# Attention with an FP4 feed-forward block: another way to normalise the last batch's second half of heads

## The chip, the cores and the metric

The kernel runs on one core of a Trainium2 chip. The metric is the device time of the whole launch in microseconds (us); the kernel before takes 1032.02 us, the median of three runs (1031.75 to 1033.77). A lower number is better.

## The reference, cut to what matters

One transformer block over x of shape 16 x 512 x 128 (16 batches, 512 tokens, 128 channels), all in fp32. Attention has 16 heads of 8 channels, four key/value groups.

```
xn = layernorm(x)
q, k = rope(xn @ Wq.T + bq), rope(xn @ Wk.T + bk);  v = xn @ Wv.T + bv
probs = softmax(q k^T / sqrt(8))          # over the 512 source tokens
context = probs @ v
attn = context @ Wo.T + bo
ffn = fp4_linear(silu(fp4_linear(xn, w_gate)) * fp4_linear(xn, w_up), w_down)
out = x + attn + ffn
```

fp4_linear rounds both of its operands to FP4 in blocks of 16. What matters for this case is the division inside the softmax: the kernel multiplies exponentials with V first and divides the context by the sums of the exponentials afterwards.

## The kernel before, in words

The instruction order on each engine is written out by hand. A loop index i runs from -2 to 16; in step i the engines work on batch i's scores (stage C), on its feed-forward (F), on the projections of the batches after it (A, B), and on the output of batch i-1 (O). Step 16 has stage O alone: it is the end of the last batch, number 15. Inside a step, each engine walks 32 slots n.

For each batch PE (TensorE) makes the scores twice: as `sc` (L562), of which DVE (VectorE) takes row maxima (L821), and transposed as `scT` (L575), of which ACT (ScalarE) takes exponentials into `probs` (L690). For the last 16 slots of the last batch the transposed scores go to the `sc` banks instead. PE multiplies `probs` with V into `cps` (`context`, L587). `cps` has 128 partitions: it holds one half of the heads (gp = 0), then the other (gp = 1). V carries a column of ones, so that in every group of 16 partitions of `cps` eight hold a context and one of the others holds the head's sum of exponentials for each of the 512 tokens.

From there the sums go this way, for both halves together:

- DVE copies `cps` to `craw[:, gp]` (`copy_context`, L879), and POOL (GpSimd) clears the partitions that aren't context in `cm[:, gp]` (`mask_context`, L1075).
- SP issues a transfer of the eight rows of sums to `dsum`, 64 elements wide on 64 partitions per half (`gather_sums`, L355).
- DVE inverts all of `dsum` to `drec` (`invert_sums`, L922). It is one instruction for the two halves, so it waits for both gathers.
- SP stores `drec` in DRAM (`d_scr`, L434, two transfers), and then loads each row of inverses eight times over into `rep` (L437).
- POOL adds the two masked halves into `ctxn` (L1081) and multiplies by `rep` (L1084, `divide_context`).

For the feed-forward, POOL and DVE round the hidden values `hh` (`hidden_scales`, `hidden_magic`, `rounding_h`: L887, L892, L772, L776, L1028 to L1036). PE turns `hh` in three chunks (unit "hT", L537, four transposes each) into the PSUM bank `misc`, and ACT copies each chunk to `hT` (L678). All three use `misc`, so a chunk's transposes wait for the copy of the chunk before. Then PE does 24 matmuls with the down weights (`down`, L551, eight per chunk in the profile's count) into `misc`, and adds the output projection of `ctxn` (unit "out", L542, eight more in that count). DVE adds x (L856) and SP stores the result (L458).

What SP does is one queue in program order, with waits between. In step i = 15 its last items are the gather of the first half's sums of batch 15, the last row of maxima, and the store of batch 14's output; in step 16, the gather of the second half, the two stores of `drec`, the load of `rep`, and the output's store.

Of the kernel before, what the change touches and what calls it, by code (L numbers as in the profile page):

```python
# [128 lines left out]
def block_kernel(nc, x, wqT, wqrT, wkkT, wvT, woT, bq2, bk2, bv_rows, bo_row, ctx_rows, w_ffn,  # L129
                 rope_q, rope_k, eye, q_scr, k_scr, d_scr, out):  # L130
    ctx = ExitStack()
    with ctx:
# [62 lines left out]
        drec = sb("drec", [P, 64])  # L195
        rep = sb("rep", [P, S])
        ctxn = sb("ctxn", [P, S])

        xmag = sb("xmag", [P, S])
        xst = sb("xst", [P, 4, S // QB])  # L200
# [64 lines left out]
        s_ctxn = sem("context_ready")  # L265
        s_cm = sem("context_masked")
        s_cmerge = sem("context_merged")
        s_xam = sem("x_blockmax")
        s_xs = sem("x_scale")
        s_xr = sem("x_rscale")  # L270
# [37 lines left out]
        def in_sc(b, e):  # L308

            return last_batch(b) and e >= 2 * (LAST_SCORES + 2)  # L310

        def transposed(b, e):

# [48 lines left out]
        def _(sp):  # L362
# [38 lines left out]
            def body(i, par, st):  # L401
                if "S" in st:
                    for j in range(3):
                        store_k(0, j)
                    for g in range(KV):
                        store_q(0, g)
                    for g in range(KV):
                        load_q(0, 0, g)
                    return
                if i == -1:  # L410
                    for half in range(2):
                        sp.wait_ge(s_k[half], 3 * 16)
                    for j in range(3):
                        store_k(1, j)
                    load_max(0, 0, 0)
                    for g in range(KV):
                        sp.wait_ge(s_q[g], 16)
                        store_q(1, g)
                    return
                if "B" in st:  # L420
                    load_q(i + 1, 1 - par, 0)
                    sp.wait_ge(s_kw, 3 * 16 * (i + 2))
                    load_k(sp, i + 1, 1 - par, 0)
                if "O" in st:
                    gather_sums(sp, i - 1, 1)
                if "B" in st:
                    load_q(i + 1, 1 - par, 1)
                if "C" in st:
                    load_max(i, par, 1)
                if "O" in st:  # L430
                    sp.wait_ge(s_drec, i)
                    gate(sp, s_rep, 16 * (i - 1))
                    for gp in range(2):
                        sp.dma_start(d_scr[:, gp, :], drec[64 * gp:64 * gp + 64, :]).then_inc(s_dw, 16)  # L434
                    sp.wait_ge(s_dw, 2 * 16 * i)
                    gate(sp, s_ctxn, i - 1)
                    sp.dma_start(rep[:, :], repeated(d_scr, 0, 16, S, S, HD)).then_inc(s_rep, 16)  # L437
                if "B" in st:
                    load_q(i + 1, 1 - par, 2)
                    load_k(sp, i + 1, 1 - par, 1)  # L440
                    load_q(i + 1, 1 - par, 3)
                if "C" in st:
                    load_max(i, par, 2)
                if "A" in st:
                    for half in range(2):
                        gate(sp, s_k[half], 3 * 16 * (i + 2))
                    for j in range(3):
                        store_k(i + 2, j)
                if "C" in st:
                    gather_sums(sp, i, 0)  # L450
                    load_max(i, par, 3)
                if "A" in st:
                    for g in range(KV):
                        gate(sp, s_q[g], 16 * (i + 2))
                        store_q(i + 2, g)
                if "O" in st:
                    sp.wait_ge(taken["out"], i)
                    sp.dma_start(out[i - 1], ob[:, :]).then_inc(s_out, 16)  # L458
                if "B" in st:
                    load_max(i + 1, 1 - par, 0)  # L460
# [10 lines left out]
        def _(pe):  # L471
# [14 lines left out]
            def unit(u, par):  # L486
# [45 lines left out]
                if kind == "hT":  # L532
                    if k == 0:
                        pe.wait_ge(s_hq, 2 * b + 2)
                    r, n = FCH[k]
                    for t in range(TT):
                        last = nc.tensor.transpose(misc[0:n, t * P:t * P + P], hh[:, par, t, r:r + n],  # L537
                                                   ident[:, :])
                    return last
                pe.wait_ge(s_ctxn, b + 1)  # L540
                for t in range(TT):
# [36 lines left out]
            def context(b, par, m):  # L578
# [11 lines left out]
                                            tile_position=(0, 32 * j))  # L590
                last.then_inc(s_pv, 1)

            def body(i, par, st):
                us = units(i, st)
                prev = before(i)
                if "C" in st and "O" not in st:
# [30 lines left out]
        def _(act):  # L627
# [25 lines left out]
            def take(u):  # L653
                kind, b, k = u
                act.wait_ge(ready[kind], nth(u))
                if kind == "mT":

                    if k == 0:
                        gate(act, s_m[KV - 1], 16 * b)
                    else:  # L660
                        act.wait_ge(s_m[k - 1], 16 * (b + 1))
                    nc.scalar.copy(mrow[:, :], misc_b[0:3 * GH * TT, 0:P]).then_inc(taken[kind], 1)  # L662
                elif kind == "xnT":
                    gate(act, ready["v"], b)
                    nc.scalar.copy(xnT[:, :], misc[:, :]).then_inc(taken[kind], 1)  # L665
                elif kind == "xqT":
                    gate(act, ready["up"], TT * b)
                    nc.scalar.copy(xqT[:, :], misc[:, :]).then_inc(taken[kind], 1)
                elif kind == "gate":
                    gate(act, s_u, TT * b + k - 1)  # L670
                    nc.scalar.copy(gs[:, k % 2, :], misc[:, 0:FF]).then_inc(taken[kind], 1)
                elif kind == "up":
                    gate(act, s_h, TT * b + k - 1)
                    nc.scalar.mul(up[:, k % 2, :], misc[:, 0:FF], 0.5).then_inc(taken[kind], 1)
                elif kind == "hT":
                    gate(act, ready["out"], b)
                    n = FCH[k][1]
                    nc.scalar.copy(hT[0:n, k, :], misc[0:n, :]).then_inc(taken[kind], 1)  # L678

            def squash(u):  # L680
                kind, b, k = u
# [33 lines left out]
        def _(dve):  # L715
# [158 lines left out]
            def copy_context(b, gp):  # L874
# [3 lines left out]
                    gate(dve, s_dsum, 16 * 2 * b)  # L878
                nc.vector.tensor_copy(craw[:, gp, :], cps[:, :]).then_inc(s_ctx, 1)  # L879

            def hidden_scales(b, half, par):
                n = 2 * FF // QB
                a, r = slice(n * half, n * half + n), slice(2 * half, 2 * half + 2)
# [40 lines left out]
            def body(i, par, st):  # L924
                us = units(i, st)
                for n in range(SLOTS):
# [31 lines left out]
                        root_step(ROOT_SLOTS.index(n))  # L958
                    if n == 2 and "A" in st and i != -1:
                        normalise(i + 2, par)  # L960
                    if n == 5 and "O" in st:
                        invert_sums(i - 1)
                    if "B" in st:
                        if n == 6:
                            input_scales(i + 1, 1 - par)
# [2 lines left out]
                    if "F" in st:  # L968
                        if n in (12, 22):
                            hidden_scales(i, n // 16, par)  # L970
                        if n in (14, 26):
                            hidden_magic(i, n // 26, par)

            iterate(dve, body, prepare)

# [2 lines left out]
        def _(pool):  # L978
# [107 lines left out]
            def body(i, par, st):  # L1086
# [23 lines left out]
                    rounding_h(i, 0, par)  # L1110
                if "C" in st:
                    split_max(i, 3)
                if "O" in st:
                    divide_context(i - 1)
                if "C" in st:
                    mask_context(i, 0)
# [8 lines left out]
                    split_max(i + 1, 0)  # L1125
                if "F" in st:
                    rounding_h(i, 1, par)

            def scale_weights():

# [96 lines left out]
```

## Time and profile before

| | |
|---|---|
| median of three runs | 1032.02 us |
| range of the three | 1031.75 to 1033.77 us |
| the profiled execution's own time | 1033.36 us |
| its span, first to last instruction | 1031.5 us |
| mean granted TensorE clock in the span | 0.985 of full speed |
| busy PE / DVE / ACT / POOL | 998.0 / 863.2 / 700.6 / 604.2 us |

The profile is of one execution. Its time is 1.9 us above its span, and 1.3 us above the median. All moments below are in us from the start of the span. "PEclk" is the granted clock of TensorE: 1.00 is 2.4 GHz, 0.50 is 1.2 GHz. PE's matmul records overlap one another, since matmuls are pipelined; an fp32 matmul or transpose is counted as the passes that the profile shows.

### The profile page before, as it was taken

Reading aid. Unit: us, or ns where it says so; the run is one execution under the profiler, and the core shown is the slowest. Engines: PE = TensorE matmul, PEld = TensorE weight load, DVE = VectorE, ACT = ScalarE, POOL = GpSimd, SP = SyncE. Lnnn points to the kernel's source line nnn. Section 1 sums busy time; section 2 is a strip of 40 time slices with the busy share of each in tenths; the row PEclk is TensorE's granted clock in tenths of the full one; section 3 lists DMA queues with packets and bytes.
Section 4 is the critical chain, followed back from the end, with each engine's and each line's share of the span. In section 5 each row is a group of like instructions: output and inputs, shape, how many; then the busy total and the mean of one; then the engine's idle time right before and its main releaser. Section 6 shows DMA issues by size and latency. Waiting matters only on the chain.

```text
span 1031.5 us, 16932 instructions
## 1 busy us (share of the span) xinstructions
PE 998.0 (97%) x5705; PEld 385.9 (37%) x5705; DVE 863.2 (84%) x1232; ACT 700.6 (68%) x1371; POOL 604.2 (59%) x907
## 2 busy tenths in 40 slices
PE   3899999999999999999999999999999999999997
PEld 2333334343433434333343433434343343434334
DVE  7889988989988797988979798897888879788861
ACT  1176776767777676767767677676767767677783
POOL 5647384574837647484664738557483764746253
PEclk9689999999999999999999999999999999999998
DMA  5420101112011110201111011111201112020000
GB/s 175 146 60 22 54 23 56 45 29 71 9 55 45 44 58 18 74 14 57 47 41 57 22 55 32 56 46 28 71 14 50 45 45 58 18 77 7 14 13 33
DMA packets 38697, 48.59 MB, mean 47 GB/s; under 512 B 18385, under 2 KB 25298, under 8 KB 38610
## 3 DMA queue, kind: packets, MB, share of 16 engines
q1 hardware_dynamic: 38274, 46.63, 15.0%
q8 instruction: 46, 0.75, 0.3%
q10 hardware_dynamic: 336, 0.87, 0.2%
q14 instruction: 41, 0.34, 0.1%
HBM read 33.59 MB, written 12.58 MB: 45 GB/s over the span
## 4 chain that ended last, share of the span: by engine, by line
PE 88%; DVE 6%; ACT 3%; issue 1%; DMA 1%; POOL 1%; POOLq 0%; SPq 0%; DVEq 0%
PE cps L587 23%; PE scT L575 21%; PE sc L562 19%; PE misc L529 7%; PE misc L551 4%; DVE negm L821 3%; PE misc L537 2%; ACT probs L690 2%; PE misc L501 2%; PE misc L516 2%; PE misc L542 2%; PE misc L503 1%; PE misc L495 1%; PE misc L490 1%; ACT xnT L665 1%
## 5 line engine op out<-in xcount | busy, mean ns | idle before, releaser
L821 DVE TENSOR_REDUCE negm<-sc 128x2 f32<-128x1024 f32 x512 | 608.0, 1214 | 113.9 <-PE sc L562 110.8
L690 ACT ACTIVATE probs<-scT 128x512 f32<-128x512 f32 x996 | 541.4, 595 | 216.2 <-PE scT L575 211.4
L575 PE MATMUL scT<-Q,K 75*128 75x512 bf16 x996 | 382.1, 384 | 3.7 <-ACT probs L690 2.5
L562 PE MATMUL sc<-K,Q 72*128 72x512 bf16 x1024 | 354.0, 387 | 6.9 <-DVE negm L821 4.1
L587 PE MATMUL cps<-probs,V 128*32 128x512 f32 x2048 | 273.3, 606 | 0.5 <-ACT probs L690 0.5
L575 PEld LDWEIGHTS scT<-Q,K 75*128 75x128 bf16 x996 | 97.8, 98 | 260.3 <-ACT probs L690 192.1
L562 PEld LDWEIGHTS sc<-K,Q 72*128 72x128 bf16 x1024 | 100.8, 99 | 94.1 <-DVE negm L821 21.8
L1032 POOL TENSOR_TENSOR hh<-hh,hmag 128x704 f32<-128x704 f32 x32 | 53.8, 1680 | 108.3 <-DVE hmag L776 108.3
L1043 POOL TENSOR_TENSOR hh<-gt,up 128x352 f32<-128x352 f32 x64 | 58.9, 929 | 65.0 <-DVE gt L851 54.0
L587 PEld LDWEIGHTS cps<-probs,V 128*32 128x32 f32 x2048 | 40.3, 108 | 91.0 <-ACT probs L690 56.4
L997 POOL TENSOR_SCALAR mp<-negm 128x16 bf16<-128x16 f32 x64 | 14.9, 233 | 101.0 <-DVE negm L821 100.3
L551 PEld LDWEIGHTS misc<-wdT,hT 128*128 128x128 f32 (+1 forms) x384 | 49.2, 197 | 26.6 <-ACT hT L678 13.5
L1028 POOL TENSOR_TENSOR xn<-xn,xst 128x512 f32<-128x512 f32 x16 | 16.9, 1057 | 68.8 <-DVE xst L911 68.8
L551 PE MATMUL misc<-wdT,hT 128*128 128x128 f32 (+1 forms) x384 | 55.1, 289 | 0.7 <-ACT hT L678 0.7
L1034 POOL TENSOR_TENSOR hh<-hh,hmag 128x704 f32<-128x704 f32 x32 | 53.6, 1675 | 2.5
L1028 POOL TENSOR_TENSOR hh<-hh,hst 128x704 f32<-128x704 f32 x32 | 44.4, 1387 | 15.0 <-DVE hst L892 14.9
L529 PE MATMUL misc<-wgT,xqT 128*128 128x352 f32 x128 | 49.0, 464 | 0.0
L529 PE MATMUL misc<-wuT,xqT 128*128 128x352 f32 x128 | 48.5, 460 | 0.0
L1036 POOL TENSOR_TENSOR hh<-hh,hst 128x704 f32<-128x704 f32 x32 | 44.5, 1391 | 2.5
L662 ACT COPY mrow<-misc 48x128 bf16<-48x128 bf16 x64 | 16.5, 258 | 37.7 <-PE misc L490 37.7
L678 ACT COPY hT<-misc 128x512 f32<-128x512 f32 (+1 forms) x48 | 28.0, 583 | 19.0 <-PE misc L537 18.9
L851 DVE SCALAR_TENSOR_TENSOR gt<-th,gs 128x352 f32<-128x352 f32 x64 | 40.0, 625 | 0.0
(123 smaller groups left out, 1024.2 us busy)
## 6 DMA issues: line engine op xcount, KB each, us to landing
Q<-q_scr SPq DMA_DIRECT2D x64, 288.0 KB
q_scr<-qp SPq DMA_DIRECT2D x64, 96.0 KB, 1.9
K<-k_scr SPq DMA_DIRECT2D x90, 48.0 KB
x_all<-x SPq DMA_DIRECT2D x16, 256.0 KB, 6.2
rep<-d_scr SPq DMA_DIRECT2D x16, 256.0 KB, 3.3
out<-ob SPq DMA_DIRECT2D x16, 256.0 KB, 2.0
k_scr<-kp SPq DMA_DIRECT2D x48, 32.0 KB
Q<-mrow SPq DMA_DIRECT2D x64, 12.0 KB
```

Of the source, the lines that this page charges most:

```text
L529: return nc.tensor.matmul(misc[:, 0:FF], xqT[:, k * P:k * P + P], (wgT if kind == "gate" else wuT)[:, :], start=True, stop=True)
L551: nc.tensor.matmul(misc[:, t * P:t * P + P], hT[0:n, c, t * P:t * P + P], wdT[0:n, c, :], start=c == 0 and t == 0, stop=False)
L562: nc.tensor.matmul(sc[:, q % NS, :], Q[0:KC, par, h, t * P:t * P + P], K[0:KC, par, h // GH, :], start=True, stop=True).then_inc(s_sc, 1)
L575: nc.tensor.matmul(transposed(b, e), K[0:KM, par, g, c * P:c * P + P], Q[0:KM, par, GH * g + j, :], start=True, stop=True).then_inc(s_scT, 1)
L587: last = nc.tensor.matmul(cps[32 * j:32 * j + 32, :], V[:, par, c, g, :], probs[:, (4 * m + j) % NP, :], start=m % 8 == 0, stop=m % 8 == 7 ...
L690: nc.scalar.activation(probs[:, e % NP, :], transposed(b, e), ACT.Exp, scale=SCALE).then_inc(s_exp, 1)
L821: nc.vector.tensor_reduce(negm[:, g, col:col + 2], sc[:, q % NS:q % NS + 2, :], AX.X, ALU.max, negate=True).then_inc(s_max, 1)
L1028: nc.gpsimd.tensor_tensor(blocks(v), blocks(v), each(st[:, 3, :]), ALU.mult).then_inc(s, 1)
L1032: nc.gpsimd.tensor_tensor(v, v, mag, ALU.add).then_inc(s_t, 1)
L1034: nc.gpsimd.tensor_tensor(v, v, mag, ALU.subtract).then_inc(s_t, 1)
L1036: nc.gpsimd.tensor_tensor(blocks(v), blocks(v), each(st[:, 1, :]), ALU.mult).then_inc(s_q, 1)
L1043: nc.gpsimd.tensor_tensor(hh[:, par, k, :], gt[:, k % 2, :], up[:, k % 2, :], ALU.mult).then_inc(s_h, 1)
```

## The change

Only the last batch (number 15) is handled otherwise.

- The first half's sums are inverted by themselves in step 15 (`invert_first`, on DVE after slot 24, 64 partitions), and SP stores and spreads them there, ahead of the store of batch 14's output. POOL multiplies the first half's masked context by `rep` at the end of step 15 and writes `ctxn`.
- The second half's sums make no transfer. PE turns `craw[:, 1]` into the bank `sc[:, 0]` (four transposes), so that a token's sums lie along its own partition. DVE inverts the 32 columns that matter (`inv`), copies each one 16 times over (`invs`, 128 x 512), and PE turns that back into `sc[:, 1]` (four transposes). DVE multiplies the masked context of the second half by it and adds the result to `ctxn` (`scale_last`).
- The hidden transposes of the last batch go to three different banks (`hidden_place`: two of `scT`, and `misc`), so none waits for a copy.
- PE's step 16 is a function of its own (`finish`) with this order: the last context matmuls, hidden chunks 0 and 1, the turn of the sums, hidden chunk 2, the turn back of the inverses, the 24 down matmuls, the output projection.
- DVE's `hidden_magic` of the second half comes after slot 23 in place of 26 in the last batch.

```diff
+        def hidden_place(b, k):
+            return (scT[:, 0, :], scT[:, 1, :], misc[:, :])[k] if last_batch(b) else misc[:, :]
...
+                if i == NB - 1:
+                    sp.wait_ge(s_drec, NB)
+                    sp.wait_ge(s_rep, 16 * i)
+                    sp.dma_start(d_scr[:, 0, :], drec[0:64, :]).then_inc(s_dw, 16)
+                    sp.wait_ge(s_dw, 2 * 16 * i + 16)
+                    sp.wait_ge(s_ctxn, i)
+                    sp.dma_start(rep[:, :], repeated(d_scr, 0, 16, S, S, HD)).then_inc(s_rep, 16)
...
+            def finish(b, par):
+                context(b, par, SLOTS // 2 - 1)
+                for k in range(2):
+                    unit(("hT", b, k), par).then_inc(ready["hT"], 1)
+                pe.wait_ge(s_ctx, 2 * b + 2)
+                for t in range(TT):
+                    last = nc.tensor.transpose(sc[:, 0, t * P:t * P + P], craw[:, 1, t * P:t * P + P],
+                                               ident[:, :])
+                last.then_inc(s_tail, 1)
+                pe.wait_ge(taken["out"], b)
+                unit(("hT", b, 2), par).then_inc(ready["hT"], 1)
+                pe.wait_ge(s_inv, 2)
+                for t in range(TT):
+                    last = nc.tensor.transpose(sc[:, 1, t * P:t * P + P],
+                                               invs[:, 8 * t:8 * t + 8, :].rearrange("p a c -> p (a c)"),
+                                               ident[:, :])
+                last.then_inc(s_turn, 1)
+                pe.wait_ge(taken["hT"], 3 * b + 3)
+                for c in range(3):
+                    down(b, c)
+                unit(("out", b, 0), par).then_inc(ready["out"], 1)
...
+            def invert_first(b):
+                dve.wait_ge(s_dsum, 16 * (2 * b + 1))
+                dve.wait_ge(s_dw, 2 * 16 * b)
+                nc.vector.reciprocal(drec[0:64, :], dsum[0:64, :]).then_inc(s_drec, 1)
+
+            def scale_last(b):
+                dve.wait_ge(s_tail, 1)
+                nc.vector.reciprocal(inv[:, :], sc[:, 0, :].rearrange("p (n c) -> p n c", c=16)[:, :, 0]
+                                     ).then_inc(s_inv, 1)
+                dve.wait_ge(s_inv, 1)
+                nc.vector.tensor_copy(invs[:, :, :], each(inv[:, :])).then_inc(s_inv, 1)
+                dve.wait_ge(s_turn, 1)
+                dve.wait_ge(s_cm, 2 * b + 2)
+                nc.vector.tensor_tensor(cm[:, 1, :], cm[:, 1, :], sc[:, 1, :], ALU.mult).then_inc(s_scaled, 1)
+                dve.wait_ge(s_scaled, 1)
+                dve.wait_ge(s_first, 1)
+                nc.vector.tensor_tensor(ctxn[:, :], ctxn[:, :], cm[:, 1, :], ALU.add).then_inc(s_ctxn, 1)
...
-                        if n in (14, 26):
-                            hidden_magic(i, n // 26, par)
+                        if n in (14, 23 if last_batch(i) else 26):
+                            hidden_magic(i, n // 23, par)
...
+                if i == NB - 1:
+                    pool.wait_ge(s_cm, 2 * i + 1)
+                    pool.wait_ge(ready["out"], i)
+                    pool.wait_ge(s_rep, 16 * NB)
+                    nc.gpsimd.tensor_tensor(ctxn[:, :], cm[:, 0, :], rep[:, :],
+                                            ALU.mult).then_inc(s_first, 1)
```

## Rows read from the trace of the kernel before

**Rows 1.** The page: busy time of the engines; shares of the chain that ended last.

```profile
PE 998.0 (97%) x5705; PEld 385.9 (37%) x5705; DVE 863.2 (84%) x1232; ACT 700.6 (68%) x1371; POOL 604.2 (59%) x907
PE 88%; DVE 6%; ACT 3%; issue 1%; DMA 1%; POOL 1%; POOLq 0%; SPq 0%; DVEq 0%
```

**Rows 2.** The chain that ended last, its last 16 us: start, us, what.

```profile
1015.53 1.11 PE cps L587 x8
...
1016.67 0.70 DVE craw L879
...
1017.39 1.85 DMA dsum<-craw
...
1019.26 0.56 DVE drec L922
...
1019.84 0.61 SPq L434
...
1020.49 1.74 DMA d_scr<-drec
...
1022.25 3.13 DMA rep<-d_scr
...
1025.48 1.30 POOLq L132
...
1026.83 1.50 PE misc L542 x8
...
1028.35 0.69 DVE ob L856
```

**Rows 3.** Timeline of the end: start, us, engine, instruction, idle time before it.

```profile
1016.53 0.66 PE L537 MATMUL misc<-ident,hh 128*128 128x128 f32 x4
...
1017.46 0.69 POOL L1075 TENSOR_SCALAR cm<-craw,rows 128x512 f32<-128x512 f32 x1 [3.82 <-DVE craw L879]
...
1017.86 0.66 PE L537 MATMUL misc<-ident,hh 128*128 128x128 f32 x4 [0.68 <-ACT hT L678]
...
1018.55 0.59 ACT L678 COPY hT<-misc 128x512 f32<-128x512 f32 x1 [0.75 <-PE misc L537]
...
1020.51 4.57 PE L551 MATMUL misc<-wdT,hT 128*128 128x128 f32 x24 [0.67 <-ACT hT L678]
```

**Rows 4.** DVE's groups by shape: count, busy us, mean ns.

```profile
L911 DVE RECIPROCAL xst<-xst 128x32 f32<-128x32 f32 x16 | 5.6, 353 | 0.6
L776 DVE TENSOR_SCALAR xmag<-xmag 128x512 f32<-128x512 f32 x16 | 6.8, 427 | 0.5
```

**Rows 5.** Stretches, all engines: length, busy PE, PEld, DVE, ACT, POOL, granted clock.

```profile
1015.00:1016.00 1.00, 0.49 (x10) 0.16 (x8) 0.00 (x0) 0.48 (x1) 0.00 (x0) 1.00 0.00 0
...
1018.00:1019.00 1.00, 0.52 (x4) 0.28 (x3) 0.00 (x0) 0.45 (x1) 0.92 (x2) 1.00 0.07 16
...
1020.60:1020.70 0.10, 0.10 (x1) 0.10 (x2) 0.00 (x0) 0.00 (x0) 0.00 (x0) 0.87 0.00 0
```

**Rows 6.** Stretches, the down matmuls (L551) alone: length, PE, PEld, granted clock.

```profile
1003.00:1004.50 1.50, 1.16 (x8) 0.97 (x8) 1.00 0.07 17
...
1023.00:1024.00 1.00, 1.00 (x7) 1.00 (x7) 0.50 0.35 119
...
1024.20:1025.20 1.00, 0.88 (x8) 0.69 (x7) 1.00 0.21 72
```

**Rows 7.** Timeline of the last batch's middle: where the moved steps would stand.

```profile
995.71 0.66 SPq L355 DMA_DIRECT2D dsum<-craw  x1
...
1008.13 0.53 DVE L776 TENSOR_SCALAR hmag<-hmag 128x704 f32<-128x704 f32 x1
...
1011.95 0.34 SPq L458 DMA_DIRECT2D out<-ob  x1
1012.25 1.39 POOL L1036 TENSOR_TENSOR hh<-hh,hst 128x704 f32<-128x704 f32 x1
```

**Rows 8.** The 16 loads of `rep`: time from issue to landing.

```profile
DMA to landing us min/median/max: 3.1/3.3/4.9
```

More of the change, by code:

```diff
@@ L197, in block_kernel @@
         ctxn = sb("ctxn", [P, S])
+        inv = sb("inv", [P, TT * 8])
+        invs = sb("invs", [P, TT * 8, 16])
         xmag = sb("xmag", [P, S])
@@ L267, in block_kernel @@
         s_cmerge = sem("context_merged")
+        s_tail = sem("last_sums_turned")
+        s_inv = sem("last_sums_inverted")
+        s_turn = sem("last_inverses_turned")
+        s_scaled = sem("last_context_scaled")
+        s_first = sem("last_first_half_ready")
         s_xam = sem("x_blockmax")
@@ L423, in body @@
                     load_k(sp, i + 1, 1 - par, 0)
-                if "O" in st:
+                if "O" in st and i < NB:
                     gather_sums(sp, i - 1, 1)
@@ L429, in body @@
                     load_max(i, par, 1)
-                if "O" in st:
+                if "O" in st and i < NB:
                     sp.wait_ge(s_drec, i)
@@ L536, in unit @@
                     for t in range(TT):
-                        last = nc.tensor.transpose(misc[0:n, t * P:t * P + P], hh[:, par, t, r:r + n],
-                                                   ident[:, :])
+                        last = nc.tensor.transpose(hidden_place(b, k)[0:n, t * P:t * P + P],
+                                                   hh[:, par, t, r:r + n], ident[:, :])
                     return last
@@ L591, in context @@
                 last.then_inc(s_pv, 1)
+            def finish(b, par):
[19 more added lines that the diff above has]
+                unit(("out", b, 0), par).then_inc(ready["out"], 1)
             def body(i, par, st):
+                if i == NB:
+                    finish(i - 1, 1 - par)
+                    return
                 us = units(i, st)
@@ L677, in take @@
                     n = FCH[k][1]
-                    nc.scalar.copy(hT[0:n, k, :], misc[0:n, :]).then_inc(taken[kind], 1)
+                    nc.scalar.copy(hT[0:n, k, :], hidden_place(b, k)[0:n, :]).then_inc(taken[kind], 1)
             def squash(u):
@@ L960, in body @@
                         normalise(i + 2, par)
-                    if n == 5 and "O" in st:
+                    if n == 5 and "O" in st and i < NB:
                         invert_sums(i - 1)
+                    if n == 5 and i == NB:
+                        scale_last(i - 1)
+                    if n == 24 and i == NB - 1:
+                        invert_first(i)
                     if "B" in st:
@@ L1112, in body @@
                     split_max(i, 3)
-                if "O" in st:
+                if "O" in st and i < NB:
                     divide_context(i - 1)
```

## The prediction

> **What bounds the kernel now.** I read the page first. PE is busy for 97% of the span and holds 88% of the chain that ended last [rows 1], so in the body of the kernel nothing that frees another engine can pay. The change touches only the last batch, so the second view is the chain at its end [rows 2]. The last context matmuls end at 1016.64 (1015.53 + 1.11). From there until the last DVE addition begins at 1028.35, the chain leaves PE: DVE's copy of the second half, the gather of the sums (1.85), the inversion (0.56), SP's issue of two stores (0.61), the store (1.74), the load that spreads the inverses (3.13), POOL's product (1.30, under the line of a helper), then PE's output projection (1.50). These are 11.7 us in which PE has only 12 hidden transposes and 24 down matmuls to do beside the projection. The third view, the timeline of the end, shows that this work isn't what ends last: the 24 down matmuls run from 1020.51 to 1025.08 [rows 3], and PE then stands until 1026.83 [rows 2]. So the tail is bound by the chain of transfers, with PE's own work 1.75 us behind it. The fourth view is the granted clock [rows 5, 6]: it matters as soon as PE is what ends last.
>
> **The change part by part.** I go along the new order on PE from 1016.64, which nothing before it moves.
>
> 1. *Removed.* Of the chain above, the gather, the stores and the load of `rep` are off the path: 1.85 + 0.61 + 1.74 + 3.13 = 7.3 us, with the inversion (0.56), POOL's product (1.30) and small gaps. What PE and DVE do instead takes their place, and must be laid out in time.
>
> 2. *Hidden chunks 0 and 1, turn of the sums.* Four transposes alone take 0.66 us from the first start to the last end, and two sets of them are now kept apart by 0.68 us of waiting for ACT [rows 3]. In the new order the banks differ and the waits go. I take 0.55 us for each further set behind another (0.66 without the overlap of the pipeline, an estimate from that row). Chunk 0 ends at 1017.19 as now, chunk 1 at about 1017.75. `craw` is there at 1017.37 [rows 2], so the turn of the sums follows at once and ends at about 1018.3. Chunk 2 follows and ends at about 1018.85. ACT copies chunk after chunk at 0.59 each [rows 3]: the third copy ends at about 1019.5.
>
> 3. *DVE's inversion and copy.* The trace has a reciprocal of 128x32 in SBUF at 0.353 [rows 4]; the new one reads 32 columns spaced 16 apart from PSUM. I take 0.35. Its bounds are 0.35 and the 0.56 of the 64-wide one [rows 2]. The copy of 128x512 with a repeated source has no row. The nearest one-source operation from SBUF to SBUF takes 0.427 [rows 4], and the DVE copy out of PSUM of the same size 0.70 [rows 2]. I take 0.43, and 0.70 as the other bound. With 0.03 per handover, as between the rows of the chain, `invs` is ready at 1018.33 + 0.35 + 0.03 + 0.43 = 1019.14; with both upper bounds at 1019.6.
>
> By the Trainium skill ("VectorE: DVE Perf Modes", the perf-mode tier table) a fp32 copy within SBUF reaches a double rate, which a PSUM operand forbids. The trace's 427 against 700 ns agrees in kind. The page doesn't say whether a repeated source keeps that rate. By it the copy is the lower bound, and otherwise the sum would be 0.27 us later.
>
> 4. *Turn back.* 0.66 for four transposes that stand alone [rows 3]: from 1019.17 to 1019.83 (to 1020.3 with the upper bounds). The third hidden copy (1019.5) is then already done.
>
> 5. *Down and output projection on PE.* Eight matmuls at full clock take 1.16 from first start to last end [rows 6]. Less an overlap of 0.07, they follow one another at 1.09 per eight; 32 of them (24 down, 8 output) take 4 x 1.09 + 0.07 = 4.43 us. They start in the shadow of the last transpose, at about 1019.8, and end at about 1024.25.
>
> 6. *The second half's scaling on DVE.* A product with one PSUM operand and an addition, 0.69 each by the output's addition [rows 2]: 1019.86 + 0.69 + 0.03 + 0.69 = 1021.3. The projection needs `ctxn` only after the 24 down matmuls, at 1023.1. So this is hidden with 1.8 us to spare, and without that cover it would cost 1.4 us. POOL's mask of the second half ends at 1018.15 [rows 3], well before the product wants it.
>
> 7. *The first half, moved ahead.* DVE is free from 1008.66, the end of `hidden_magic` [rows 7], and the gather of the first half was issued at 995.71 [rows 7]. So `invert_first` runs at 1008.7 to 1009.25 (at most 0.56). Behind it on DVE is only the output's addition of batch 14, which today begins after PE's projection at 1011.2 and ends shortly before the store at 1011.95 [rows 7]. SP: one store, 0.61 + 1.74, lands by 1011.6; the load of `rep` takes 3.3, at most 4.9 [rows 8], and lands at about 1014.9, at most 1016.5. Batch 14's store stands behind the wait for the first store in SP's queue; its data is ready at 1011.9, so it moves by at most the 0.6 of an issue, and nothing waits for it until 1024. On POOL the product (1.30) stands after the last rounding, which ends at 1013.64 [rows 7]: it runs from 1014.9 to 1016.2, at latest 1017.8. POOL's mask is behind it, at 1017.4 to 1018.15 today, and the product of step 6 wants it at 1019.86: 1.7 us of cover. I cost this part at nothing. Moving `hidden_magic` from slot 26 to 23 costs nothing either, since DVE has no work in between.
>
> **The sum.** DVE's last addition starts at about 1024.3 in place of 1028.35, that is 4.0 us earlier, and the output's transfer behind it is unchanged. The new path is the turn, DVE's two small steps, the turn back, and 32 matmuls. The profiled execution (1033.36, span 1031.5) would be at 1029.3. It lies 1.3 above the median of the runs, so I take the difference from the median: 1032.02 - 4.0 = 1028.0 us.
>
> **The clock.** Today the granted clock is 1.00 until 1020.7 and 0.50 thereafter [rows 5], back to 1.00 before 1024.2 [rows 6]. Ahead of the fall PE was busy for only about half of the time, 0.52 in one microsecond for instance [rows 5], because of three waits of 0.67 or so [rows 3]. In the new order PE stands for about 0.3 us once between 1016.5 and the end. A single microsecond with PE at 0.49 (1015 to 1016) didn't make the clock fall [rows 5]. So I take full clock to the end of the projection.
>
> The Trainium skill ("TensorE: Matmul & The Clock Gate", "What's actually happening") says that the halved clock is the resting state, released by activity, and that the moments of change are not tied to the kernel's start. No row here shows the second. By it the fall would sit elsewhere in other executions; the sum for the fall itself is the first rival.
>
> **The rivals.**
>
> - *The clock falls all the same.* For it: transposes make up most of PE's work between 1016.6 and 1019.8, and the rows don't show whether they keep the clock up alone. Against: the short idle time. From 1020.51 to 1024.2 some 16 of the 24 down matmuls were done [rows 3, 6], which is 0.22 us each; at full clock one takes 1.09 / 8 = 0.136. If the clock falls at 1020.7 and returns at 1024.1 as today, then 6 are done before the fall, 16 in it, and the last 10 take 1.4: the end is at 1025.5, a gain of 2.8, 1029.2 us. At half clock to the end, 32 x 0.22 = 7.0 us from 1019.8 gives 1026.8: a gain of 1.5, 1030.5 us.
> - *The turned path costs more than its rows.* Upper bounds of step 3 together take 0.5 from the gain: 3.5, 1028.5 us. I count this with the forecast. To bring the gain under 0.2%, which is about 2.06 us and about what a measurement of this kernel can tell from no change, the turn would have to be 1.9 us slower, which no row supports; or the body of the kernel would have to pay for the new buffers, semaphores and code, for which I see no place. This is also the case in which the change shows nothing: 1031.5 us.
> - *The first half's inverses come late (slower).* Place: POOL's wait for `rep` at the end of step 15, with the mask of the second half queued behind it. From the landing of `rep`, the way to `ctxn` is 1.30 + 0.69 (mask) + 0.69 + 0.03 + 0.69 = 3.4 us. The projection wants `ctxn` at 1023.1, so a landing up to 1019.7 is free, and the kernel is slower than before only if it lands after about 1023.5, some 8.6 us later than worked out. Then each us costs one: at 1026 the time is 1034.5 us. For it: SP's queue is in order, and one late semaphore ahead of the store would hold all. Against: the gather, the last `ctxn` and the previous `rep` are all of the step before, and the slowest of 16 loads was 4.9 us [rows 8].
>
> **How the numbers follow.** Forecast with full clock, 3.4 to 4.3 us gained: chance 0.68. Clock falls, 1.5 to 2.9 gained: 0.20. Nothing to be seen: 0.07. Slower: 0.05. The forecast's own range is 1027.3 to 1028.9, its bounds widened by 0.3 us since runs of one kernel differ by more than that here. The range for 8 in 10 takes in the most of the clock's case: 1026.9 to 1030.3 us. Faster by over 0.2%: 0.68 and nearly all of the 0.20, except half-clock to the end, 0.87. Within 0.2%: 0.08. Slower: 0.05.
>
> **What the profile of the changed kernel would show.** Steps 2 to 4: four sets of four transposes on PE from 1016.5, the waits of 0.68 gone, one idle time of about 0.3 before the turn back; DVE's reciprocal near 0.35 and its copy near 0.43. Step 5: the down matmuls start at about 1019.8, and the projection follows them with no wait; the last addition begins 7.7 us after the last context matmuls end, against 11.7 now. Step 7: the load of `rep` is issued near 1011.6, and POOL's product ends before 1017.4. The chain at the end has no transfer but the output's. The prediction is wrong if PE waits for `ctxn` before the projection, if the clock is 0.50 in the down matmuls, if the copy takes near 1 us, or if the body before 1015 has moved.

## The result, and the profile after

The changed kernel takes 1027.08 us (median of five runs, 1026.26 to 1028.2), the kernel before 1032.02 us. The ratio is 0.9946, with a 95% interval of 0.9935 to 0.9957: 0.54% faster, 4.9 us between the medians. A repetition beside other runs of before gave 0.9950 (0.9938 to 0.9962). The prediction was 1028.0 us within 1026.9 to 1030.3; the median lies barely inside that range, and outside the forecast's own range (1027.3 to 1028.9), on the fast side. The ratio isn't that of the two medians (0.9952), and by it the change is worth more: 0.9946 x 1032.02 = 1026.4 us, 5.6 us less, and that is below the wide range too.

The profiled execution took 1026.26 us, its span is 1024.5 us. The chain that ended last, in its last part (start, us, what), answers to [rows 2]:

```profile
1013.61 1.06 PE cps L605 x8
1014.67 1.02 PE scT L555 x8
1015.69 0.46 PE sc L618 x4
...
1016.18 0.37 DVE inv L934
...
1016.57 0.44 DVE invs L937
...
1017.05 0.66 PE sc L625 x4
1017.71 2.68 PE misc L569 x24
1020.39 0.91 PE misc L560 x8
...
1021.32 0.69 DVE ob L900
```

No transfer is left in it, and from the last context matmuls to the addition it is all PE's but for 0.9 us of DVE with its handovers. The last context matmuls end at 1014.67 (1013.61 + 1.06) and the last addition starts at 1021.32: 6.65 us, against 1028.35 - 1016.64 = 11.71 us in [rows 2]. I call this stretch the end from here on. It is 5.06 us shorter.

The timeline of the end (start, us, engine, instruction, idle time before it) answers to [rows 3] and [rows 7]:

```profile
1006.65 0.54 DVE L929 RECIPROCAL drec<-dsum 64x64 f32<-64x64 f32 x1
...
1009.00 0.58 SPq L473 DMA_DIRECT2D rep<-d_scr  x1
...
1012.39 1.27 POOL L1200 TENSOR_TENSOR ctxn<-cm,rep 128x512 f32<-128x512 f32 x1 [0.68 <-DMA rep<-d_scr]
...
1014.74 0.69 DVE L923 COPY craw<-cps 128x512 f32<-128x512 f32 x1 [4.74 <-PE cps L605]
...
1015.53 0.69 POOL L1143 TENSOR_SCALAR cm<-craw,rows 128x512 f32<-128x512 f32 x1 [1.86 <-DVE craw L923]
...
1016.18 0.36 DVE L934 RECIPROCAL inv<-sc 128x32 f32<-128x32 f32 x1 [0.75 <-PE sc L618]
1016.57 0.43 DVE L937 COPY invs<-inv 128x512 f32<-128x512 f32 x1
...
1017.05 0.66 PE L625 MATMUL sc<-ident,invs 128*128 128x128 f32 x4 [0.48 <-DVE invs L937]
...
1017.75 0.69 DVE L940 TENSOR_TENSOR cm<-cm,sc 128x512 f32<-128x512 f32 x1 [0.75 <-PE sc L625]
1018.47 0.69 DVE L943 TENSOR_TENSOR ctxn<-ctxn,cm 128x512 f32<-128x512 f32 x1
```

POOL's product of the first half waits 0.68 us for `rep` and is done at 1013.66, 1.9 us before its mask of the second half can begin. PE stands once, for 0.48 us. `ctxn` is complete at 1019.16, and PE comes to it at 1020.3.

The stretches of one microsecond in which the down matmuls end and the projection runs (length, busy PE, PEld, DVE, ACT, POOL, granted clock) answer to [rows 5, 6]; the clock column stays at 1.00:

```profile
1019.00:1020.00 1.00, 1.00 (x11) 1.00 (x10) 0.16 (x1) 0.00 (x0) 0.00 (x0) 1.00 0.00 0
1020.00:1021.00 1.00, 1.00 (x11) 1.00 (x10) 0.00 (x0) 0.00 (x0) 0.00 (x0) 1.00 0.00 0
```

**Where the rest of the difference between the two profiles is.** The last context matmuls end 1.97 us earlier than before, in a part that the change doesn't touch. That is the start of the kernel. The first transposed scores, in the chain of before and then of after:

```profile
50.30 0.43 PE scT L575
```

```profile
48.24 0.43 PE scT L593
```

These 2.06 us were there by then, and the bodies are alike behind them. Nothing points to an effect of the change: in the twelve profiles of this study, of ten kernels that differ only at the last batch, the last context matmuls ended anywhere from 1014.65 to 1017.23. The five profiles without the turn have 1015.33 to 1017.23 (before 1016.64 and 1016.29), the seven with it 1014.65 to 1017.11 (the changed kernel 1014.67 and 1015.02). Most of that scatter is there at the start: in the twelve, the first transposed scores begin between 48.03 and 50.18, and from there to the end of the last context matmuls it is 966.5 to 967.4 us in each. In all of them but fill_gap_split_out, whose last addition is another, the launch's time is the start of the last addition plus 4.9 to 5.0 us. So each profile's time splits into a part that scatters by 2.6 us and the end. The end is what the experiments below are read by; the times confirm it where the effect is large enough.

### The profile page after: what moved, and what is told of

Read it like the earlier page. It is cut to its first block, busy times and chain, and to the rows that moved or that the text cites. A ratio compares the mean times of both kernels' runs of the same rounds, so it can differ in the third digit from the quotient of the medians.

```text
span 1024.5 us, 16948 instructions
## 1 busy us (share of the span) xinstructions
PE 991.4 (97%) x5713; PEld 382.3 (37%) x5713; DVE 865.2 (84%) x1236; ACT 700.6 (68%) x1371; POOL 602.8 (59%) x906
## 4 chain that ended last, share of the span: by engine, by line
PE 88%; DVE 6%; ACT 3%; issue 1%; POOL 1%; DMA 0%; DVEq 0%; POOLq 0%
PE cps L605 24%; PE scT L593 21%; PE sc L580 19%; PE misc L547 7%; PE misc L569 5%; DVE negm L865 3%; PE misc L555 2%; ACT probs L734 2%; PE misc L521 2%; PE misc L560 1%; PE misc L519 1%; PE misc L534 1%; PE misc L508 1%; PE misc L513 1%; ACT xnT L709 1%
```

## The experiments

**One part of the change at a time, on the kernel before.** `banks_alone` has only the banks and PE's order:

```diff
+            return (scT[:, 0, :], scT[:, 1, :], misc[:, :])[k] if last_batch(b) else misc[:, :]
...
+            def finish(b, par):
+                context(b, par, SLOTS // 2 - 1)
+                for k in range(3):
+                    if k == 2:
+                        pe.wait_ge(taken["out"], b)
+                    unit(("hT", b, k), par).then_inc(ready["hT"], 1)
+                pe.wait_ge(taken["hT"], 3 * b + 3)
+                for c in range(3):
+                    down(b, c)
+                unit(("out", b, 0), par).then_inc(ready["out"], 1)
```

Expected: 

> The kernel before with one part of the change: the hidden chunks of the last batch go to three banks and PE's last step runs without waits for copies; sums still go by the three transfers. Theory A (the end is bound by the chain of transfers): the down matmuls end near 4.5 us after them starting about 1.8 us earlier, PE only waits longer for the inverses, and the time from the end of the last context matmuls to the start of DVE's last addition stays 11.7 us; total 1032 us, a gain within 0.3 us, or a loss up to 0.3 where the longer idle time puts the projection at half clock. Theory B (the banks are a main part of the gain of 4.9 us): 2 us or more faster.

Measured: 1032.75 us, ratio 1.0003 (0.9994 to 1.0012). PE's lines of the timeline:

```profile
1017.51 2.94 PE L555 MATMUL misc<-wdT,hT 128*128 128x128 f32 x24 [0.77 <-ACT hT L697]
...
1025.70 2.08 PE L546 MATMUL misc<-wo,ctxn 128*128 128x128 f32 x8 [5.25 <-POOL ctxn L1103]
```

The down matmuls end at 1020.45, and PE then waits 5.25 us. The granted clock is 0.50 from 1024 on, and the projection takes 2.08 us, where the same eight alone at full clock take 1.16 (first_half_alone, below). So the end is 12.49 us long. That is 0.78 more than in the first profile of before, and what the second profile of before has (12.50, below), where the projection was at half clock too. Theory A holds, B falls: alone, the banks give nothing.

`first_half_alone` inverts and stores the first half's sums in step 15 (with `hidden_magic` at slot 23, as in the change). It doesn't load them into `rep` there: one load of all inverses stays at the end. Two of its edits:

```diff
+                if i == NB - 1:
+                    sp.wait_ge(s_drec, NB)
+                    sp.wait_ge(s_rep, 16 * i)
+                    sp.dma_start(d_scr[:, 0, :], drec[0:64, :]).then_inc(s_dw, 16)
...
-                    for gp in range(2):
+                    for gp in range(i == NB, 2):
```

Expected: 

> The kernel before with another part alone: the first half's sums are inverted and stored in step 15, the second half still goes through gather, inversion, store and the load of all inverses. Theory A: only one of the two store issues leaves the chain, about 0.6 us; 11.1 us from the last context matmuls to the last addition; total near 1031.4 us. Theory B (handling the first half early is what pays, since the last load finds less to do): 2 us or more faster.

Measured: 1032.42 us, ratio 0.9999 (0.9991 to 1.0008). In the chain the store follows the inversion without the issue of a first one:

```profile
1017.97 1.84 DMA dsum<-craw
...
1019.84 0.56 DVE drec L937
...
1020.42 1.76 DMA d_scr<-drec
...
1022.20 3.32 DMA rep<-d_scr
...
1026.97 1.17 PE misc L546 x8
```

The end is 10.94 us, 0.77 shorter than in [rows 2]: 0.61 for the issue, 0.33 for a projection at full clock, less 0.19 for a slower load. Theory A had 11.1 us. The times can't tell it from nothing: the expected 0.6 us lie inside the interval of the ratio.

`no_turn` has both parts. Its edits are those of banks_alone and of first_half_alone together, of which two are shown:

```diff
+            return (scT[:, 0, :], scT[:, 1, :], misc[:, :])[k] if last_batch(b) else misc[:, :]
...
+                if i == NB - 1:
+                    sp.wait_ge(s_drec, NB)
+                    sp.wait_ge(s_rep, 16 * i)
+                    sp.dma_start(d_scr[:, 0, :], drec[0:64, :]).then_inc(s_dw, 16)
```

Expected: 

> The kernel before with both other parts of the change (banks of their own for the hidden chunks, first half's sums inverted and stored early), but with the second half's sums still going by gather, store and load. Theory A (only the turn on PE takes the transfers off the chain): 10.9 to 11.8 us from the last context matmuls to the last addition, depending on whether the projection is at full or half clock after PE's long wait; total within 0.5 us of before. Theory B (the parts need one another, and together without the turn give half of the gain or more): 2.5 us or more faster.

Measured: 1032.96 us, ratio 0.9996 (0.9986 to 1.0007); the end is 11.83 us, with the projection at half clock (2.09 us). That is 0.67 less than in the profile of before with the projection at half clock (12.50), again the issue of one store, and too little for the times. So without the turn nothing is gained that the times can tell: the turn is what takes the transfers off the chain. Storing the first half early and the three banks don't pay by themselves, alone or together.

Two things these three kernels leave out. They load all inverses once, at the end, where the change loads and multiplies the first half's in step 15; that early load moves as much as the one load of before (256 KB), and no run has it without the turn. And no run has the turn without the early first half. That the turn alone would be enough isn't shown; rep_thrice below shows that it pays less when the first half's inverses come late.

**The banks taken back from the changed kernel.** `one_bank`:

```diff
-            return (scT[:, 0, :], scT[:, 1, :], misc[:, :])[k] if last_batch(b) else misc[:, :]
+            return misc[:, :]
...
+                pe.wait_ge(taken["out"], b)
                 for k in range(2):
+                    if k:
+                        pe.wait_ge(taken["hT"], 3 * b + k)
                     unit(("hT", b, k), par).then_inc(ready["hT"], 1)
                 pe.wait_ge(s_ctx, 2 * b + 2)
...
-                pe.wait_ge(taken["out"], b)
+                pe.wait_ge(taken["hT"], 3 * b + 2)
```

Expected: 

> The changed kernel with the hidden chunks all in one bank again, each waiting for the copy of the one before; everything else stays. Theory A (PE's own order is now what ends last): chunk 1 starts 0.7 us later and all behind it, so the last addition starts 0.9 to 1.3 us later, about 7.6 to 8.0 us after the last context matmuls; total near 1028.2 us at full clock. If the waits also make the granted clock fall in the down matmuls, 24 of them take up to 4.6 us in place of 2.7, and the total is near 1030 us. Theory B (DVE's small steps or the clock have nothing to do with it, banks are free): no change from 1027.1 us.

Measured: 1027.89 us, ratio to before 0.9960 (0.9947 to 0.9974). The two intervals of the changed kernel overlap this one, so the times don't tell the two apart. In its profile the end is 7.79 us, 1.14 more than in both profiles of the changed kernel, and within the 7.6 to 8.0 that theory A had. The chain shows ACT's copies in it:

```profile
1014.65 0.60 PE misc L555 x4
1015.28 0.59 ACT hT L725
...
1015.92 0.67 PE misc L555 x4
...
1016.61 0.59 ACT hT L725
...
1017.92 0.66 PE sc L628 x4
1018.58 2.93 PE misc L569 x24
```

With the transfers gone, PE's order is what ends last, and there the banks are worth 1.1 us by the profiles. The granted clock stayed at 1.00 in the down matmuls in spite of the waits.

**What a down matmul costs.** `down_twice` does the last batch's down matmuls twice, so that its feed-forward part is doubled:

```diff
-                for c in range(3):
-                    down(b, c)
+                for r in range(2):
+                    for c in range(3):
+                        down(b, c, r)
```

Expected: 

> The changed kernel with the last batch's 24 down matmuls done twice (its feed-forward part is then doubled for that batch): what 24 more cost is their price when they follow one another without other work. Theory A (the step of 0.136 us each in the prediction was mis-sized, and 0.112 us is right): 2.7 us more, total 1029.8 us. Theory B (the 0.136 us, read off groups of eight): 3.3 us more, total 1030.4 us. The profile decides between them: 48 in 5.4 us or in 6.5 us.

Measured: 1030.84 us, ratio to before 0.9983 (0.9974 to 0.9992). That is 2.8 us over the repetition of the changed kernel (1028.08), whose runs of before have nearly the same median as those beside this one (1033.1 and 1032.99), and 3.8 us over its first median, when before was at 1032.02; by the ratios it is 3.4 us over the repetition. The times thus don't choose between 2.7 and 3.3 us. The chain does:

```profile
1019.48 5.36 PE misc L569 x48
```

48 take 5.36 us, 0.112 each, as theory A had it. The end is 9.33 us, 2.68 longer.

**Late inverses of the first half.** `rep_thrice`:

```diff
-                    sp.dma_start(rep[:, :], repeated(d_scr, 0, 16, S, S, HD)).then_inc(s_rep, 16)
+                    for r in range(3):
+                        sp.wait_ge(s_rep, 16 * (i + r))
+                        sp.dma_start(rep[:, :], repeated(d_scr, 0, 16, S, S, HD)).then_inc(s_rep, 16)
```

Expected: 

> The changed kernel with the load of the first half's inverses issued three times, one after the other, so that POOL's product waits for the third. Theory A (the rival of the prediction, late inverses, is hidden by about 4 us and then costs one for one): the third load lands 6.6 us later, near 1019 in the times of the changed kernel's profile; 1.27 + 0.70 + 0.69 + 0.03 + 0.69 us later, at 1022.4, the context is ready, 2.1 us after PE wants it: 2.1 us more, up to 3.0 if PE's wait puts the projection at half clock; total 1029.2 to 1030.1 us against 1027.1. Theory B (POOL's part isn't on PE's way): no change.

Measured: 1030.88 us, ratio to before 0.9980 (0.9971 to 0.9989); 2.8 us over the repetition of the changed kernel in the same session. The timeline shows the queue behind the late load:

```profile
1021.52 1.27 POOL L1202 TENSOR_TENSOR ctxn<-cm,rep 128x512 f32<-128x512 f32 x1 [7.33 <-DMA rep<-d_scr]
1022.77 0.69 POOL L1145 TENSOR_SCALAR cm<-craw,rows 128x512 f32<-128x512 f32 x1
1023.56 0.69 DVE L942 TENSOR_TENSOR cm<-cm,sc 128x512 f32<-128x512 f32 x1 [4.12 <-POOL cm L1145]
1024.29 0.69 DVE L945 TENSOR_TENSOR ctxn<-ctxn,cm 128x512 f32<-128x512 f32 x1
1025.03 1.77 PE L562 MATMUL misc<-wo,ctxn 128*128 128x128 f32 x8 [2.20 <-DVE ctxn L945]
```

The third load landed at 1021.36, 4.25 us behind the last context matmuls. In the changed kernel it landed 2.3 us ahead of them, at about 1012.4. From landing to the complete context it took 3.63 us, so a landing up to 2.0 us behind the context matmuls is free (PE wants the context 5.6 us behind them, less 3.63): 4.3 us of cover. What lies beyond cost PE 2.20 us, and another 0.87 because the projection then stood alone (1.16 at full clock, against 0.91 behind other work) and ran partly at half clock (1.78; the granted clock is 0.70 in 1025 to 1026 and 0.50 after): the end is 9.72 us, 3.07 longer. Theory A holds, with the loss at the upper end of its 2.1 to 3.0 us. The slower rival is a real mechanism, and is well covered.

**The repetition.** `after_again` is the changed kernel, with no edit.

Expected: 

> The changed kernel unaltered, on the same chip and beside the same runs of before as the kernels sent with it. The end from the last context matmuls to the last addition should again be 6.65 us (11.7 before), whatever the first 50 us take; the ratio to before near 0.995. If the gain were an accident of the start of the kernel, where the two profiles differ by 2 us, the ratio would move towards 1.

Measured: 1028.08 us, before 1033.1 us in the same session, ratio 0.9950 (0.9938 to 0.9962); the end is 1021.67 - 1015.02 = 6.65 us. Both medians are 1 us above the first ones, the ratio stands.

**The kernel before again.** `before_again` is the kernel before, with no edit.

Expected: 

> The kernel before once more, for a second profile of its end. If the waits between the hidden chunks are what makes the granted clock fall to 0.50 at the down matmuls, it falls again and the 24 take about 4.6 us. If the moment of the fall isn't tied to the kernel's own order, they may as well take 2.9 us, as they did in first_half_alone with the same waits. Either way 11.4 to 12.4 us from the last context matmuls to the last addition, since the down matmuls aren't in the chain.

Measured: one execution, 1033.71 us. PE's lines:

```profile
1017.52 0.66 PE L537 MATMUL misc<-ident,hh 128*128 128x128 f32 x4 [0.68 <-ACT hT L678]
1018.85 0.64 PE L537 MATMUL misc<-ident,hh 128*96 128x128 f32 x4 [0.68 <-ACT hT L678]
1020.16 2.94 PE L551 MATMUL misc<-wdT,hT 128*128 128x128 f32 x24 [0.67 <-ACT hT L678]
1026.68 2.08 PE L542 MATMUL misc<-wo,ctxn 128*128 128x128 f32 x8 [3.58 <-POOL ctxn L1084]
```

The same kernel with the same waits kept full clock in the down matmuls (2.94 us against 4.57 in [rows 3]) and lost it in the projection (2.08 against 1.50 in [rows 2]). The granted clock by stretches, with PE's busy time first:

```profile
1018.00:1019.00 1.00, 0.32 (x4) 0.15 (x2) 0.09 (x1) 0.59 (x1) 1.00 (x1) 1.00 0.08 16
...
1024.00:1025.00 1.00, 0.00 (x0) 0.00 (x0) 0.00 (x0) 0.00 (x0) 0.00 (x0) 0.95 0.16 57
1025.00:1026.00 1.00, 0.00 (x0) 0.00 (x0) 0.00 (x0) 0.00 (x0) 0.64 (x1) 0.50 0.00 0
```

So the waits of 0.68 us don't settle where the clock falls: the first profile showed it in the down matmuls, this one only after PE had stood since 1023.1. The end is 12.50 us here and 11.71 in the first profile; what differs is mainly the projection's clock. The gain of the change is thus 5.1 to 5.9 us by the ends alone, depending on the execution of before, which fits the 5.2 to 5.6 us that the two ratios give.

**Two kernels beyond the change.** `fill_gap` puts chunk 0's down matmuls into PE's one wait:

```diff
-            return (scT[:, 0, :], scT[:, 1, :], misc[:, :])[k] if last_batch(b) else misc[:, :]
+            return (scT[:, 0, :], scT[:, 1, :], cps[:, :])[k] if last_batch(b) else misc[:, :]
...
-                pe.wait_ge(taken["out"], b)
                 unit(("hT", b, 2), par).then_inc(ready["hT"], 1)
+                pe.wait_ge(taken["out"], b)
+                down(b, 0)
                 pe.wait_ge(s_inv, 2)
...
-                for c in range(3):
+                for c in (1, 2):
                     down(b, c)
```

Expected: 

> The changed kernel with the eight down matmuls of chunk 0 ahead of the turn back, in PE's wait for DVE's inversion and copy; chunk 2 of the hidden values goes to the bank of the context so that the output bank is free for them. Theory A (PE's order ends last, and its one wait of 0.48 us is lost time; the second half's scaling on DVE has about 1.2 us of cover): the wait goes, 6.1 to 6.2 us from the last context matmuls to the last addition, 0.5 us faster, 1026.6 us. Theory B (DVE's steps end last, the turn back is what matters): 0.45 us slower, since the turn back starts later.

Measured: 1027.53 us, ratio to before 0.9945 (0.9932 to 0.9958). The chain has PE alone from the context to the addition:

```profile
1016.63 1.02 PE scT L555 x8
1017.65 0.45 PE sc L618 x4
1018.10 0.44 PE cps L555 x4
1018.53 0.89 PE misc L569 x8
1019.43 0.44 PE sc L626 x4
1019.86 1.79 PE misc L569 x16
1021.65 0.91 PE misc L560 x8
```

The end is 5.95 us, 0.70 shorter, where 0.5 had been expected: the wait of 0.48 went, and the turn back now follows other work and costs 0.44 in place of 0.66.

`fill_gap_split_out` is fill_gap with the output added and stored in two halves, from two banks:

```diff
+            return sc[:, 2, :] if last_batch(b) and t >= 2 else misc[:, :]
...
+                    for r in range(2):
+                        sp.wait_ge(s_half, 2 + r)
+                        sp.dma_start(out[i - 1][:, 256 * r:256 * r + 256],
+                                     ob[:, 256 * r:256 * r + 256]).then_inc(s_out, 16)
```

Expected: 

> The same as fill_gap, and the last batch's output in two halves, in banks of their own: DVE adds and SP stores the first two tiles while PE does the other two. Theory A: of the last addition (0.69 us) only that of the second half (about 0.42) is behind PE, and the last transfer moves 128 KB in place of 256: 0.3 to 0.5 us faster than fill_gap, near 1026.2 us. Theory B (a second store of SP costs its issue, 0.33 us or more, on the path): the same as fill_gap or 0.2 us slower.

Measured: 1026.89 us, ratio to before 0.9942 (0.9929 to 0.9955). From the last context matmuls to the end of the last addition it takes 6.4 us (1022.42 + 0.43 - 1016.46), against 5.95 + 0.69 = 6.64 in fill_gap and 7.34 in the changed kernel. From the last context matmuls to the end of the launch, the output's transfer included, the profiled execution takes 10.45 us against fill_gap's 10.90, within the 0.3 to 0.5 us that had been expected. So by the profiles both versions beat the changed kernel, by 0.7 and by 0.95 us up to the last addition. By the times against before their intervals overlap the changed kernel's (0.9950 beside them), and that they are faster isn't shown by the times.

## Why the prediction was right or wrong, point by point

**What bounds the end** was right: the chain of transfers. banks_alone, first_half_alone and no_turn left the transfers in the chain and gave nothing that the times can tell; with the turn they are gone and 5.06 us with them. What the turn gives without the early first half wasn't run.

**Step 1** (7.3 us of transfers off the path) was right, as the chain after shows.

**Step 2** was nearly right. The three sets of transposes ahead of the inversion end 1.48 us behind the context matmuls, predicted 1.66. A further set costs 0.43 to 0.46, not 0.55. PE's idle time before the turn back is longer for it, 0.48 us and not 0.3.

**Step 3** was right: 0.358 for the reciprocal from PSUM with a step of 16, and 0.427 for the repeating copy, predicted 0.35 and 0.43. The bounds of 0.56 and 0.70 weren't needed.

The Trainium skill ("VectorE: DVE Perf Modes", the perf-mode tier table) gives a fp32 copy within SBUF a double rate. The trace agrees for the repeating source, which that table doesn't name: a source repeated 16 times within SBUF took 427 ns, the same as the plain operation of that size in [rows 4].

**Step 4** was right to the digit, 0.66.

**Step 5 is the step that failed in its size.** It priced 32 matmuls at 1.09 per eight, 4.43 us. They took 2.68 + 0.91 = 3.59 us. The trace of before had what was needed, two groups of eight down matmuls, the first behind a wait and the second behind other PE work, and the length of a single record (min/median/max in ns):

```profile
1003.25 1.16 PE L551 MATMUL misc<-wdT,hT 128*128 128x128 f32 x8
...
1004.89 1.08 PEld L551 LDWEIGHTS misc<-wdT,hT 128*128 128x128 f32 x8
1005.11 1.06 PE L551 MATMUL misc<-wdT,hT 128*128 128x128 f32 x8
...
L551 PE MATMUL misc<-wdT,hT x72: 272/275/453, 948.1 to 1024.8; 128*128 128x128 f32 x48, 97*128 97x128 f32 x24
```

The second group holds seven steps from start to start and one whole record, so a step is (1.06 - 0.275) / 7 = 0.112, which is the 0.112 that down_twice measured over 48. The first, the 1.16 of [rows 6], has another 0.10: its first weight load starts only with it, at 1003.25, where the second group's started 0.22 ahead. I took 0.07 off it and so counted most of a group's own start and end four times, where 32 in a row have them once. My own figure for half clock, 0.22 each, said the same: it is twice 0.11, and not twice 0.136. The mis-sized term, 4.43 - 3.59 = 0.84 us, is most of the 1.0 us by which the end came out shorter than forecast (6.65 against 7.7 us); step 2 is most of the rest.

**Step 6** was right: `ctxn` is complete 1.2 us ahead of PE, where 1.8 us had been expected. The difference is step 5 again, since the cover is made of down matmuls.

**Step 7** was right: POOL's product ends at 1013.66, ahead of the mask. Its cover is 4.3 us by rep_thrice, against 4.8 worked out. Three errors partly cancel in it: PE wants the context 5.6 us behind the last context matmuls and not 6.5 (step 5 again), the way from `rep` to the context took 3.63 us and not 3.4, and `rep` landed 2.3 us ahead of those matmuls and not 1.7.

**The clock.** That it would stay full to the end of the projection was right in the changed kernel, with 0.91 us for the projection in both of its profiles. But the reason given isn't borne out, so the outcome doesn't confirm it; that part may be luck. The fall at 1020.7 in [rows 5] was put down to the waits for ACT; before_again and first_half_alone had the same waits and kept full clock through the down matmuls. What the runs do show is that the projection ran at half clock behind PE's waits of 3.58, 4.59 and 5.25 us (before_again, no_turn, banks_alone), at full clock behind one of 2.93 us (first_half_alone), and partly at half clock behind waits of 2.20 us (rep_thrice) and 1.75 us (the first profile of before). So the length of the wait alone doesn't decide it either, and what does stays open.

The Trainium skill ("TensorE: Matmul & The Clock Gate", "What's actually happening") says that the moments of change aren't tied to the kernel's start. The two profiles of before agree with it: the clock falls at 1020.7 in one and just before 1025 in the other.

**The rivals.** The clock's fall (0.20) didn't occur in either profile of the changed kernel. The late inverses (0.05) didn't either; rep_thrice shows the mechanism and its price. That nothing would be seen (0.07) is excluded by the interval.

**The total.** Forecast 4.0 us, measured 4.9 between the medians, 5.2 and 5.6 by the two ratios, 5.06 by the ends of the two profiles. The forecast of 3.4 to 4.3 us was too narrow: it let DVE's steps vary, and not the step between PE's matmuls, although 32 of these steps were the largest term of the new path.

## What to carry to other kernels

At the end of a kernel, where nothing is left to hide a transfer, some 4,000 numbers (8 heads x 512 tokens) are moved across partitions faster by two turns on TensorE with a small vector step between (2.3 us here, from the end of the context's copy at 1015.43 to the product at 1017.75) than by gather, store and load (7.3 us and their waits). Once such a chain is gone, the engine that idled beside it is the bound, and edits that were worth nothing before (the banks, 0 us alone) start to pay (1.1 us by the profiles). When a group of pipelined instructions is to be priced without gaps, take the start-to-start step inside the group (0.112 us here), not the group's length over its count (0.145).

## What the runs showed of the hardware that was not expected

The time to the last context matmuls scattered by 2.6 us over twelve profiles (1014.65 to 1017.23) of kernels that are nearly the same up to there, half of the effect under study. Most of it, 2.15 us, is there by the first transposed scores, some 50 us into the kernel; what decides it stays open. And TensorE's granted clock fell in different places in two executions of one kernel: at 1020.7 in the down matmuls, and shortly before 1025 while PE stood.
